# A two-layer graph attention kernel: edge blocks of 128 rows in place of 512

## What was changed

Windows are padded to whole tiles of 128 rows, so a group of four tiles may span several windows. The loops over sorted edges have 415 groups in place of 451 (1660 tiles, 212480 rows in place of 230912). The four window numbers of a group lie in one word of six bits each, taken apart by shifts and masks on TensorE's queue. Rows lie tile by tile in DRAM, so a group's load or store has four pieces for each partition. The weighted sums keep groups of 512 rows within one window: 451 of them, each with its own start tile in the sorted table, and rows of other windows are not chosen since the key is now the whole node number less the window's first. Its weights are loaded one group at a time, and four picks are kept in place of six. In the scatter by source, the mask that leaves only earlier edges is multiplied in by VectorE after the comparison, in place of two matmuls per group that add it to the keys.

```diff
-    GROUPS = (P * COLS + WINDOWS * (GROUP - 1)) // GROUP
+    GROUPS = -(-((P * COLS + WINDOWS * (P - 1)) // P) // TILES)
+    SUMS = (P * COLS + WINDOWS * (GROUP - 1)) // GROUP
...
-    by_src_g = by_src.rearrange("(g p j) c -> g p (j c)", p=P, j=TILES)
-    CLEAR = 11
+    by_src_g = by_src.rearrange("(g j p) c -> g p j c", p=P, j=TILES)
+    CLEAR = 5
...
+    def windows_of(engine, window, i):
+        word = engine.value_load(window[0:1, bass.ds(i, 1)], min_val=0, max_val=(1 << BITS * TILES) - 1)
+        return [nc.s_assert_within((word >> (BITS * j)) & ((1 << BITS) - 1), 0, WINDOWS - 1) for j in range(TILES)]
...
                     for n in range(2):
-                        nc.tensor.matmul(ps_keys[:, n, :, :], ident_bf[:, :],
-                                         mask[:, :].unsqueeze(1).to_broadcast([P, TILES, P]),
-                                         start=True, stop=False, skip_group_check=True)
                         for j in range(TILES):
...
-                            pe.wait_ge(compared, i + 1)
+                            pe.wait_ge(masked, i + 1)
...
                     v.tensor_tensor(same[:, slot % 2, :, :, :], ps_keys[:, :, :, :],
                                     keys.unsqueeze(3).to_broadcast([P, 2, TILES, P]), ALU.is_equal).then_inc(compared, 1)
+                    dve.wait_ge(compared, i + 1)
+                    both = same[:, slot % 2, :, :, :].rearrange("p n j c -> p (n j) c")
+                    v.tensor_tensor(both, both, mask[:, :].unsqueeze(1).to_broadcast([P, 2 * TILES, P]),
+                                    ALU.mult).then_inc(masked, 1)
...
-    scores_g = scores.rearrange("(g p j) c -> g p (j c)", p=P, j=TILES)
+    scores_g = scores[0:NPOS, :].rearrange("(g j p) c -> g p j c", p=P, j=TILES)
...
-                    w = window_of(pe, window1, i)
+                    w = windows_of(pe, window1, i)
...
-                                                q_sb[:, bass.ds(w, 1), :].rearrange("p a d -> p (a d)"),
+                                                q_sb[:, bass.ds(w[j], 1), :].rearrange("p a d -> p (a d)"),
...
+    def weighted_sums(total, value_rows, weight_rows, width, heads, key, n):
+        PICKS = 4
+        def start_of(engine, i):
+            tile = engine.value_load(sum_start[n][0:1, bass.ds(i, 1)], min_val=0, max_val=TILES_MAX)
+            return tile * P
...
+                        first = start_of(sp, i)
                         wait(sp, summed, i - WIDE + 1)
-                        sp.dma_start(value[:, slot, :, :], value_groups(i)).then_inc(loaded[slot], 16)
+                        sp.dma_start(value[:, slot, :, :], value_rows[bass.ds(first, GROUP), :].rearrange(
+                            "(p j) c -> p j c", j=TILES)).then_inc(loaded[slot], 16)
...
-                        v.tensor_tensor(pick[:, slot % SLOTS, :, :],
-                                        weight[:, slot, :].rearrange("p (j c) -> p j c", j=TILES)[:, :, lo:lo + 1]
-                                        .to_broadcast([P, TILES, P]),
-                                        count1[:, :].unsqueeze(1).to_broadcast([P, TILES, P]),
-                                        ALU.is_equal).then_inc(pick_ready, 1)
+                        v.scalar_tensor_tensor(pick[:, slot % PICKS, :, :],
+                                               weight[:, slot, :].rearrange("p (j c) -> p j c", j=TILES)[:, :, key:key + 1]
+                                               .to_broadcast([P, TILES, P]), sum_first[n][:, bass.ds(i, 1)],
+                                               count1[:, :].unsqueeze(1).to_broadcast([P, TILES, P]), ALU.subtract,
+                                               ALU.is_equal).then_inc(pick_ready, 1)
```

More of the change, by code:

```diff
@@ L33 @@
 NOWHERE = 4.0e6
-BEYOND = float(1 << 23)
-SRC1, LO1, DST, KEY1, DLO1, TYPE, SEG2, SPOT2 = range(8)
+SRC1, LO1, KEY1, DKEY, DLO1, TYPE, SEG2, SPOT2 = range(8)
+SELF = LO1
 TAGS = 8
@@ L94, in gnn_kernel @@
     FULL = TAIL // TILES
-    GROUPS = (P * COLS + WINDOWS * (GROUP - 1)) // GROUP
+    GROUPS = -(-((P * COLS + WINDOWS * (P - 1)) // P) // TILES)
+    SUMS = (P * COLS + WINDOWS * (GROUP - 1)) // GROUP
     NPOS = GROUPS * GROUP
+    TILES_MAX = NPOS // P
+    BITS = 6
+    assert WINDOWS <= 1 << BITS and BITS * TILES <= 24
+    SPARE_TILES = WINDOWS + TILES
+    assert TILES_MAX - COLS <= WINDOWS
     RUN = NPOS // P
@@ L110, in gnn_kernel @@
     by_src = nc.dram_tensor("by_src", [NPOS, PAY], F32).ap()
[L111 to L114, removed]
+    values = nc.dram_tensor("values", [NPOS + GROUP, D], F32).ap()
+    scores = nc.dram_tensor("scores", [NPOS + GROUP, SROW], F32).ap()
+    by_dst = nc.dram_tensor("by_dst", [NPOS + SPARE_TILES * P, YROW], F32).ap()
+    alphas = nc.dram_tensor("alphas", [NPOS + GROUP, ZROW], F32).ap()
     names = [0]
@@ L155, in gnn_kernel @@
     window2 = sb(whole, [1, GROUPS], I32)
-    clear2 = sb(whole, [1, 2 * WINDOWS], I32)
+    clear2 = sb(whole, [1, WINDOWS + SPARE_TILES], I32)
+    sum_window = [sb(whole, [1, SUMS], I32) for _ in range(2)]
+    sum_start = [sb(whole, [1, SUMS], I32) for _ in range(2)]
+    sum_first = [sb(whole, [P, SUMS]) for _ in range(2)]
+    no_shift = sb(whole, [P, 1])
     zeros = sb(whole, [P, PAY])
@@ L227, in _ @@
                 pool.memset(ones_bf[:, :], 1.0)
-                for t in (ident, ident_bf, before, ident128, mask):
-                    pool.memset(t[:, :], 0.0).then_inc(made, 1)
+                pool.memset(no_shift[:, :], -float(P + 1))
+                for t, fill in ((ident, 0.0), (ident_bf, 0.0), (before, 0.0), (ident128, 0.0), (mask, 1.0)):
+                    pool.memset(t[:, :], fill).then_inc(made, 1)
                 pool.wait_ge(made, 5)
@@ L237, in _ @@
                                    pattern=[[-1, P]], channel_multiplier=1)
-                pool.affine_select(out=mask[:, :], in_=mask[:, :], compare_op=ALU.is_gt, fill=BEYOND, base=0,
+                pool.affine_select(out=mask[:, :], in_=mask[:, :], compare_op=ALU.is_gt, fill=0.0, base=0,
                                    pattern=[[1, P]], channel_multiplier=-1)
@@ L267, in _ @@
                 v.tensor_scalar(col(SRC1), s, float(P + 1), None, ALU.add)
-                v.tensor_copy(col(DST), d)
+                v.tensor_scalar(col(DKEY), d, float(P + 1), None, ALU.add)
                 v.tensor_copy(col(TYPE), t)
@@ L385, in _ @@
                                    zeros[:, :].unsqueeze(1).to_broadcast([P, CLEAR * TILES, PAY])).then_inc(emptied, 16)
-                pool.wait_ge(emptied, GROUPS // CLEAR * 16)
+                for table, width in ((values, D), (scores, SROW), (alphas, ZROW)):
+                    pool.dma_start(table[NPOS:NPOS + GROUP, :].rearrange("(p r) c -> p r c", p=P),
+                                   zeros[:, 0:width].unsqueeze(1).to_broadcast([P, TILES, width])).then_inc(emptied, 16)
+                pool.wait_ge(emptied, (GROUPS // CLEAR + 3) * 16)
             @block.scalar
@@ L457, in gnn_kernel @@
         edges_of = sb(st, [P, WINDOWS])
-        whole_groups = sb(st, [P, WINDOWS], I32)
-        groups_of = sb(st, [P, WINDOWS])
-        groups_upto = sb(st, [P, WINDOWS])
+        whole_number = sb(st, [P, 2, WINDOWS], I32)
+        blocks_of = sb(st, [P, 2, WINDOWS])
+        blocks_upto = sb(st, [P, 2, WINDOWS])
         zero_w = sb(st, [P, WINDOWS])
[L462 to L465, removed]
+        diagonal = sb(st, [P, 3, WINDOWS])
+        own_upto = sb(st, [P, 3])
+        tile_no = sb(st, [P, GROUPS, TILES])
+        tile_behind = sb(st, [P, GROUPS, TILES])
+        sum_no = sb(st, [P, SUMS])
+        sum_behind = sb(st, [P, SUMS])
+        digit = sb(st, [P, TILES])
+        ones_of = sb(st, [P, P])
+        spread_start = sb(st, [1, SUMS])
+        ps_window = [ps(st, [1, 512]) for _ in range(3)]
+        ps_first = ps(st, [P, 512])
         mapped = sem("mapped")
@@ L478, in _ @@
             def _(pool):
-                pool.iota(group_no[:, :], pattern=[[1, GROUPS]], base=0, channel_multiplier=0,
+                for j in range(TILES):
+                    pool.memset(digit[:, j:j + 1], float(1 << BITS * j))
+                pool.memset(ones_of[:, :], float(P))
+                pool.iota(sum_no[:, :], pattern=[[1, SUMS]], base=0, channel_multiplier=0,
+                          allow_small_or_imprecise_dtypes=True)
+                pool.iota(tile_no[:, :, :], pattern=[[1, GROUPS * TILES]], base=0, channel_multiplier=0,
                           allow_small_or_imprecise_dtypes=True).then_inc(numbered, 1)
@@ L489, in _ @@
                     pe.wait_ge(mapped, n + 1)
-                    nc.tensor.matmul(ps_window[:, :], ones[0:WINDOWS - 1, 0:1], behind[0:WINDOWS - 1, :], start=True,
-                                     stop=True).then_inc(counted_up, 1)
+                    for j in range(TILES):
+                        nc.tensor.matmul(ps_window[0][:, 0:GROUPS], digit[0:WINDOWS - 1, j:j + 1],
```

(115 more changed lines are left out.)

39 lines of the change are left out of this document (17 added, 22 removed).

## The computation

```python
h = jnp.maximum(_layernorm(x), 0.0)
# layer 0: attention over each source's edges
scores = einsum('ehd,ehd->eh', (h@Wq)[src], (h@Wk)[dst]*SCALE + edges@Wek*SCALE) @ Wexp
a   = segment_softmax(scores, src)
v_e = (h@Wv)[dst] + edges@Wev
x   = x + (segment_sum(v_e * (src == dst), src) - segment_sum(a * v_e, src)) @ Wout + bout
h = jnp.maximum(_layernorm(x), 0.0)
# layer 1: attention over each (type, target) segment
x_rel = einsum('ni,rio->rno', h, W)
alpha = leaky_relu(sum(concat(x_rel[type, src], x_rel[type, dst]) * attn[type]))
w     = segment_softmax(alpha, type * N + dst)
x     = x + segment_sum(x_rel[type, src] * w, dst)
```

## Where the time went without the edit

| | |
|---|---|
| median of three runs | 10543.62 us (10539.55 to 10546.04) |
| the profiled execution's own time | 10547.32 us |
| its span in the profile | 10545.5 us |
| TensorE busy | 8410.7 us (80%) |
| VectorE busy | 6883.7 us (65%) |
| GpSimd busy | 6869.2 us (65%) |
| ScalarE busy | 3357.7 us (32%) |
| DMA | 1328.82 MB in 1671566 packets, mean 126 GB/s |
| granted clock of TensorE | 0.907 |

### Profiler output for the unedited kernel

How to read it: one execution, slowest core, us unless ns; L and a number is a source line. 1 busy time by engine, 2 the same in 40 slices (tenths; PEclk the granted TensorE clock), 3 DMA queues, 4 the chain that set the end, 5 groups by cost and what they waited for, 6 DMA issues and landing times. The chain is left out here.

```text
span 10545.5 us, 251922 instructions
## 1 busy us (share of the span) xinstructions
PE 8410.7 (80%) x70471; PEld 7371.3 (70%) x70472; DVE 6883.7 (65%) x12750; ACT 3357.7 (32%) x11124; POOL 6869.2 (65%) x6220
## 2 busy tenths in 40 slices
PE   6979999999989999999603777877877788663477
PEld 4668888888888888888503663777777777442366
DVE  9967777777645555555397996333333333799899
ACT  0137777777633333333221002222222222221100
POOL 1137777777777777777437990777777777200699
PEclk8889999999999999999857995999999999555799
DMA  6853333333377777777825770111111111232577
GB/s 185 237 148 98 98 98 98 98 98 98 94 210 221 219 220 220 220 219 220 205 86 165 202 194 3 52 54 53 54 54 53 54 53 54 20 25 42 147 192 178
DMA packets 1671566, 1328.82 MB, mean 126 GB/s; under 512 B 681647, under 2 KB 1413921, under 8 KB 1670080
## 3 DMA queue, kind: packets, MB, share of 16 engines
q1 hardware_dynamic: 901922, 547.64, 19.0%
q0 software_dynamic: 225424, 587.00, 18.6%
q10 hardware_dynamic: 544142, 193.20, 7.0%
HBM read 777.51 MB, written 562.96 MB: 127 GB/s over the span
## 5 line engine op out<-in xcount | busy, mean ns | idle before, releaser
L1472 POOL DMA_INDIRECT by_dst<-sb x1804 | 1878.9, 1042 | 827.6 <-issue 543.8
L1498 PE MATMUL ps<-sb 128*128 x14432 | 1742.5, 279 | 472.9 <-DVE sb L1533 472.9
L847 POOL DMA_INDIRECT sb<-kv_table,sb x1804 | 1705.8, 946 | 589.1 <-issue 499.5
L1498 PEld LDWEIGHTS ps<-sb 128*128 128x128 f32 x14432 | 1658.0, 190 | 576.5 <-issue 576.5
L630 POOL DMA_INDIRECT by_src<-sb x1612 | 1677.0, 1040 | 577.8 <-issue 540.0
L1533 DVE TENSOR_SCALAR sb<-sb 128x512 f32<-128x512 f32 x1804 | 799.6, 503 | 1483.5 <-ACT sb L1515 1462.8
L1251 PE MATMUL ps<-sb 128*128 128x128 f32 x7216 | 1025.6, 286 | 577.9 <-DVE sb L1229 290.6
L1251 PEld LDWEIGHTS ps<-sb 128*128 128x128 f32 x7216 | 876.7, 192 | 726.7 <-issue 520.5
L1214 POOL TENSOR_TENSOR sb<-sb 128x512 f32<-128x512 f32 x902 | 1312.7, 1492 | 67.1 <-DMA sb<-scores 39.4
L728 PE MATMUL ps<-sb 128*128 128x49 f32 (+1 forms) x6448 | 1262.0, 311 | 0.0
L907 DVE TENSOR_TENSOR sb<-sb,ps 128x1024 f32<-128x1024 f32 x451 | 550.9, 1221 | 1049.3 <-DMA sb<-kv_table,sb 850.8
(11 more groups left out here) (212 smaller groups left out, 16339.6 us busy)
## 6 DMA issues: line engine op xcount, KB each, us to landing
by_src<-sb POOLq DMA_DIRECT2D x41, 2992.0 KB, 16.8
sb<-by_src SPq DMA_DIRECT2D x451, 272.0 KB
values<-sb ACTq DMA_DIRECT2D x451, 256.0 KB
sb<-values SPq DMA_DIRECT2D x451, 256.0 KB, 3.0
sb<-by_dst SPq DMA_DIRECT2D x451, 256.0 KB, 3.4
sb<-in_edge_attr SPq DMA_DIRECT2D x381, 256.0 KB
sb<-kv_table,sb POOLq DMA_INDIRECT x1804
by_dst<-sb POOLq DMA_INDIRECT x1804, 2.3
```

What stands on the lines that cost most here:

```text
L847: pool.indirect_dma_start(kv[:, slot, j, :], None, kv_table[:, :], bass.IndirectOffsetOnAxis(ap=target[:, slot, j:j + 1], axis=0)).then_in ...
L1472: pool.indirect_dma_start(by_dst[:, :], bass.IndirectOffsetOnAxis(ap=index[:, slot, j:j + 1], axis=0), rows[:, slot, j, :], None, bounds_c ...
L1498: last = nc.tensor.matmul(ps_feat[slot % 2][:, j, 0:FEAT], pick[:, slot % 2, t, j * P:(j + 1) * P], features[:, bass.ds(w, 1), t, :].rearr ...
```

## A guess before measuring

Where the change acts most, GpSimd issuing indirect DMAs was taken to pace the kernel. 10544 - 194 - 176 - 47 - 35 + 60 + 30 = 10182 us; predicted 10180 us, between 10070 and 10340.

## Timing with the edit

The edit cost 1.7% of the run time.

The changed kernel took 10724.26 us (median of four runs, 10721.26 to 10724.7), the kernel before 10541.58 us beside it (10538.17 to 10546.04): a ratio of 1.0172 with a 95% interval of 1.0156 to 1.0189. It is slower; the forecast was 10180 us.

A forecast was written before the change was run, and what follows sets the result against it.

The forecast's parts named there:

- the price of the unpacking: Shortened passes: unpacking four block numbers on TensorE's queue, with stores of 64 and 32 bytes, may give back 30 us.
- 36 fewer groups save 47 us: Attention pass: VectorE is never idle, 114 groups take 150 us, so 36 fewer groups save 47 us.
- the strongest way to the other side: TensorE register work and small stores eat three passes' 417 us; sums and mask cost 150: 10694 us; slower at chance 0.06.
- The edge pass: GpSimd's indirect DMAs pace it at 4.9 us a group; 36 fewer groups save 176 us.
- The scatter by target: GpSimd's indirect DMAs pace it at 5.4 us a group; 36 fewer groups save 194 us.
- The softmax: Softmax steps: 1660 columns instead of 1804, 8% of about 310 us and less in the second; about 35 us saved.
- The scatter by source: First scatter, still 403 groups at 5.5 us: GpSimd sets the pace, cutting TensorE work buys nothing; no change.
- VectorE had room for the mask: First scatter: VectorE is busy 4.0 of 5.5 us a group, so the 0.8 us mask multiply fits.
- The sums: Weighted sums, still 451 groups, VectorE 97% busy: three-operand choosing instruction estimated 5% longer, 60 us lost.

## Afterwards

### Why the prediction was wrong

**The main cause.** The kernel became slower since the attention pass grew from 591 to 1266 us, by 675 us, more than all other passes gained together. TensorE's instruction queue paces that pass now: for each group it takes four window numbers out of a word, eleven arithmetic instructions and four bounds checks one after the other, some 0.09 us each, and only then does it issue the four fetches, which need an address instruction each. Of the 1.74 us that a group takes more, 1.4 us are idle time ahead of the fetches (2.1 us in place of 0.7) and 0.27 us lie between them (their weight loads took 0.21 us and now take 0.48). With that unpacking put alone into the kernel before, the pass took 1377 us and the kernel 11330.5 us against 10549 us for the kernel before, measured beside it; with a single number taken out of the word in the changed kernel's attention pass, its small stores kept, the pass took 644 us and the kernel 10066.8 us. The granted clock of TensorE was 0.50 in this pass before and after (1.2 of 2.4 GHz, with TensorE idle a third of the time or more), so it is no part of the difference.

**The step that failed** was the price of the unpacking. The forecast put it, with the smaller stores, at 30 us in all, and let 36 fewer groups save 47 us because VectorE was never idle in this pass. No working stood behind the 30 us; the 47 us came from reading VectorE's busy time alone. TensorE was busy for only two thirds of the pass, but its idle time was hardly slack: in one group of 1.30 us its weight loads took 0.21 and 0.35 us, and the 0.72 us of "issue" ahead of the fetch was already the load of the window number, its check and the address instruction on its queue. That makes 1.28 of 1.30 us; with the mean idle time of 295.0 / 451 = 0.65 us it is 1.21 of 1.31 us. Beyond that tenth of a microsecond, what was added to this queue had to lengthen the pass, group by group: it took 3.05 us a group in place of 1.31. The prediction had named TensorE's register work as the strongest way to the other side, and its total of 10694 us is near the measured one, but by luck: that way had the limit spread over three passes that merely lost their gain, with the sums and the mask costing 150 us, and its total of 10544 + 150 leaves out the 35 us of the softmax. What happened is one pass that lost 675 us, while the scatter by target kept its gain and the edge pass most of it.

The recorded lengths of such instructions mislead: 36 ns for an arithmetic one, 18 ns for a check, against 0.09 us from start to start (fifteen of them start within 1.3 us). The Trainium skill, "Perfetto Trace Analysis", section "Sequencer-only Instruction (DRAIN, etc)", says that the profiler reports the execution alone for instructions that only the sequencer handles, and not fetch and decode or the semaphore's part. The trace agrees: 36 ns recorded, 0.093 us between starts. What fills the rest it does not show.

**The edge pass** (keys and values of the targets fetched, scores formed) was forecast to save 176 us at GpSimd's pace of 4.9 us a group, and saved 130. The same fifteen instructions sit on TensorE's queue here, ahead of its projection of the edge features. Most of them run while TensorE still works off the matmuls queued ahead, at a granted clock of 1.00, and the rest show. The waits of VectorE where it adds the fetched rows to the projections (L907 before, L970 after) tell who sets the pace; L1000 is the projection. Before, 3200 to 5000 us:

```profile
DVE sb L907 <- DMA sb<-kv_table,sb: 717.4, 290, 3.9
```

After, 3000 to 4600 us:

```profile
DVE sb L970 <- PE ps L1000: 656.5, 308, 2.2
...
PEld ps L1000 <- issue: 197.8, 308, 0.7
```

It waited for the fetched rows, and now waits for the projections, before which TensorE idles 197.8 / 308 = 0.64 us. The pace went from 2277 / 451 = 5.05 to 2148 / 415 = 5.18 us a group, and GpSimd issued 200 fetches in 250 us before and 193 after. With the bounds checks left out the pass took 5.01 us a group and saved 199 us in all, so the unpacking is what was lost.

**The scatter by target** was right: GpSimd paces it at 5.38 us a group before and after, and 193 us were saved where 194 were forecast. That it fits to a microsecond is luck, since in two other runs of the changed kernel that leave the work of GpSimd there as it is the pass took 2211 and 2212 us in place of 2234. The same unpacking costs nothing that shows here: TensorE waited for VectorE anyway, 430 us in all in the changed kernel, and the run without the bounds checks (2211 us) was no shorter than the one that kept them in this pass (2212 us). **The softmax** was right too, 44 us against 35.

**The scatter by source** was forecast to stay as it was, with GpSimd setting the pace; it became 119 us shorter. With the mask moved alone from TensorE to VectorE the kernel took 10437 us against 10549 us, and the pass was 117 us shorter: TensorE set the pace. It had shown 250.00 of 250 us busy, and GpSimd had idle time of "issue" almost alone, so it too seemed never to wait. Before:

```profile
L630 POOL DMA_INDIRECT by_src<-sb x1612 | 1677.0, 1040 | 577.8 <-issue 540.0 <-ACT sb L670 37.5 <-DMA by_src<-sb 0.3
```

```profile
1703.71 0.97 POOL L630 DMA_INDIRECT by_src<-sb  x1 [0.30 <-issue]
1705.51 0.97 POOL L630 DMA_INDIRECT by_src<-sb  x1 [0.83 <-issue]
```

The sign was there: four scatters at the median of 0.97 us, with the usual 0.30 us between them, make 5.1 us, and the pass took 2216 / 403 = 5.50 us a group. The rest lay in longer gaps, as the second line has one, and in scatters that averaged 1.04 us; the mean fell to 1.00 when TensorE's work was cut. Of two engines without visible waits the forecast took the wrong one for the pacemaker. That VectorE had room for the mask was right.

**The sums** were priced at 60 us for the three-operand instruction; its mean went from 1333 to 1352 ns, and the two steps lost 18 us. The first took 658 us before and after, so the three-operand form by itself cost nothing there, and all of the loss is in the second (654 to 672 us). GpSimd's wait for rows of the table sorted by target rose there from 26.5 to 166.9 us, but VectorE was busy almost throughout, 671.5 of 673 us, and its choosing instruction took 1362 ns on average against 1333. Why it took longer there was not tried.

### What to carry to other kernels

Register arithmetic on an engine's queue is work of that engine, about 0.09 us an instruction on TensorE's here, and a pass of 1.3 us a group had no room for fifteen of them; count them, with the bounds checks, before data is packed to save loads. Read "issue" idle time of an engine from the instructions on its queue before it is called slack, and add it to the busy time when the engine's share of a pass is judged. When two engines of a pass both show no wait, price a change to either of them.

### What the runs showed of the hardware that had not been expected

Register instructions start 0.09 us apart on TensorE's queue whether the granted clock is 1.00 (2.4 GHz) or 0.50 (1.2 GHz). The line that takes the word apart (L601; PEldq is TensorE's instruction queue) spans 1.3 us in one group of the attention pass at 0.50, and the same in one group of the edge pass at 1.00:

```profile
L601 PEldq ALU_OP  x11: 36/36/38, 3503.1 to 3504.3; - x11
L601 PEldq SEQ_ASSERT  x4: 18/18/18, 3503.3 to 3504.4; - x4
```

Leaving out the four bounds checks of each unpacking took four arithmetic instructions along, and made the attention pass of the changed kernel 296 us and the edge pass 69 us shorter; the kernel as a whole took 10334 us in place of 10724 us.
